# Nested conditional expert tiles and a single flush of the last tile in a routed mixture-of-experts kernel

**Profiler page.** The page is one execution under the profiler, slowest core; times in us unless marked ns, Lnnn a source line. Parts: engine busy times, 40 slices in busy tenths (PEclk is TensorE's granted clock), DMA queues, the critical chain, the costliest instruction groups (busy, mean ns, idle before and its releaser), DMA issues.

```text
span 489.2 us, 10704 instructions
## 1 busy us (share of the span) xinstructions
PE 391.3 (80%) x2531; PEld 271.8 (56%) x2532; DVE 277.9 (57%) x899; ACT 235.7 (48%) x490; POOL 168.3 (34%) x170
## 2 busy tenths in 40 slices
PE   5053799999999406298887999999999999999932
PEld 3032588777887202165554666666666666666522
DVE  1377678888885685467876444444544454443420
ACT  2120576776665526367675434444444444344420
POOL 2032438777765511134462221222122212212211
PEclk9657799999999756779999999999999999999986
DMA  8826367767765149933453665565566556557571
GB/s 244 249 73 225 86 212 262 262 232 235 249 233 173 43 109 318 367 68 61 91 86 70 108 110 99 88 118 105 87 103 112 101 88 113 107 89 100 105 78 13
DMA packets 91132, 69.35 MB, mean 142 GB/s; under 512 B 70683, under 2 KB 85932, under 8 KB 90616
## 3 DMA queue, kind: packets, MB, share of 16 engines
q1 hardware_dynamic: 82498, 55.35, 43.3%
q0 software_dynamic: 8032, 13.15, 14.2%
q10 hardware_dynamic: 576, 0.53, 0.4%
HBM read 42.24 MB, written 12.36 MB: 112 GB/s over the span
## 4 chain that ended last, share of the span: by engine, by line
PE 52%; DMA 12%; issue 11%; POOL 10%; DVE 7%; SPq 4%; ACT 2%; POOLq 0%; DVEq 0%; ACTq 0%
PE bank L1275 15%; PE bank L1276 15%; PE bank L1277 15%; DMA w_all<-in_x 6%; POOL routed_rows L533 4%; DMA both<-routed_rows 3%; DMA both<-both 2%; PE bank L1199 2%; POOL both L492 2%; PE bank L1284 2%; DVE both L1067 1%; POOL r_y L497 1%; POOL q_ L497 1%; DVE w_all L994 1%; POOL pw_idx L489 1%
## 5 line engine op out<-in xcount | busy, mean ns | idle before, releaser
L1275 PE MATMUL bank<-w_all,both 128*128 x576 | 175.7, 311 | 19.6 <-issue 13.2
L1276 PE MATMUL bank<-w_all,both 128*128 x576 | 177.2, 311 | 0.0
L1277 PE MATMUL bank<-w_all,both 128*128 x576 | 175.2, 310 | 0.0
L554 POOL DMA_INDIRECT out_rows<-both,tok x36 | 57.0, 1583 | 189.7 <-DVE both L1083 178.1
L1275 PEld LDWEIGHTS bank<-w_all,both 128*128 128x128 f16 x576 | 57.1, 99 | 51.6 <-issue 27.8
L696 ACT CAST both<-both 128x512 f16<-128x512 f32 x72 | 40.7, 565 | 86.6 <-DVE both L1062 68.0
L1067 DVE TENSOR_TENSOR both<-both 128x512 bf16<-128x512 f32 x72 | 50.6, 703 | 54.7 <-ACT both L696 54.7
L1062 DVE TENSOR_TENSOR both<-both,bank 128x512 f32<-128x512 f32 x72 | 44.3, 615 | 57.6 <-PE bank L1277 57.3
L1277 PEld LDWEIGHTS bank<-w_all,both 128*128 128x128 bf16 x576 | 57.2, 99 | 27.5 <-issue 1.7
L1276 PEld LDWEIGHTS bank<-w_all,both 128*128 128x128 f16 x576 | 57.1, 99 | 26.8 <-issue 1.7
L689 ACT ACTIVATE both<-bank 128x512 f32<-128x512 f32 x72 | 38.9, 540 | 48.4 <-PE bank L1277 48.4
(11 more groups left out here) (150 smaller groups left out, 485.2 us busy)
## 6 DMA issues: line engine op xcount, KB each, us to landing
w_all<-in_w_exp SPq DMA_DIRECT2D x16, 1008.0 KB, 5.3
w_all<-in_w_exp SPq DMA_DIRECT2D x2, 2688.0 KB, 18.2
both<-routed_rows SPq DMA_DIRECT2D x38, 129.0 KB, 2.1
both<-in_x_t SPq DMA_DIRECT2D x16, 128.0 KB, 2.5
w_all<-in_w_in SPq DMA_DIRECT2D x1, 1536.0 KB, 17.8
w_all<-in_x SPq DMA_DIRECT2D x1, 1536.0 KB, 27.1
both<-both SPq DMA_TRANSPOSE x72, 3.3
w_all<-in_c_w SPq DMA_DIRECT2D x1, 768.0 KB
```

The source lines that it names most:

```text
L554: nc.gpsimd.indirect_dma_start(out, bass.IndirectOffsetOnAxis(ap=tok[t.parity][:, 0:1], axis=0), yo[:, t.parity, :], None, compute_op=ALU. ...
L1275: mm(o, x_hi, w(w_hi, 0), start=first, stop=False)
L1276: mm(o, x_hi, w(w_lo, 1), start=False, stop=False)
L1277: return mm(o, x_lo, w(w_hi, 0), start=False, stop=last)
```

**Timings so far.**

| what | value |
|---|---|
| median of 3 runs | 489.49 us (489.04 to 491.52) |
| the profiled execution's own time | 491.07 us |
| its span in the trace | 489.2 us |
| TensorE matmuls, busy | 391.3 us, 80% of the span |
| TensorE weight loads, busy | 271.8 us, 56% |
| VectorE, busy | 277.9 us, 57% |
| ScalarE, busy | 235.7 us, 48% |
| GpSimd, busy | 168.3 us, 34% |
| granted TensorE clock, mean | 0.913 |
| scatter-adds of expert tiles (line 554) | 36 |

**Computes.**

```python
logits = jnp.einsum('th,eh->te', x, w_gate)
probs = jax.nn.softmax(logits, axis=-1)
topw, topi = jax.lax.top_k(probs, K)                 # E, K = 8, 2
topw = topw / jnp.sum(topw, axis=-1, keepdims=True)
g = jnp.einsum('th,eih->eti', x, w1)                 # I = 896
u = jnp.einsum('th,eih->eti', x, w3)
h = jax.nn.silu(g) * u
out = jnp.einsum('eti,ehi->eth', h, w2)
y = jnp.einsum('te,eth->th', comb, out)
```

**Patch.** The conditions of the expert tiles are entered one inside the other and all close together behind the last tile, on each of the five engines that use `tiles_needed`. On TensorE the flush of the last tile, which had one conditional copy for each possible count, is a single copy whose tile number is the count's register less one. Its wait on `yo_done` has to have the same form as the others, so VectorE raises that semaphore once before the expert tiles, and both readers of it count one more. VectorE's own last scaling keeps its conditional copies.

```diff
+class LastTile:
+    def __init__(self, n):
+        self.n = n
+
+    def at(self, scale=1, offset=0):
+        return self.n * scale + (offset - scale) if offset != scale else self.n * scale
...
 def tiles_needed(engine, n, body, last=NT):
-    for t in range(LEAST, last):
-        with engine.If(n > t):
+    with ExitStack() as nest:
+        for t in range(LEAST, last):
+            nest.enter_context(engine.If(n > t))
             body(Tile(t // 2, t % 2))
...
-                pool.wait_ge(yo_done, t.at(1, 1))
+                pool.wait_ge(yo_done, t.at(1, 2))
...
+            dve.sem_inc(yo_done, 1)
             rest_of_xs(Tile(0, 0))
...
-                if h == 0 and not t.is_first():
-                    pe.wait_ge(yo_done, t.at())
+                if h == 0:
+                    pe.wait_ge(yo_done, t.at(1, 1))
...
             tiles_needed(pe, n, expert_step)
-            for i in range(LEAST - 1, NT):
-                with pe.If(n == i + 1):
-                    t = Tile(i // 2, i % 2)
-                    e = expert_of(t)
-                    down(t, e, 0)
-                    down(t, e, 1)
+            last_tile = LastTile(n)
+            e = expert_of(last_tile)
+            down(last_tile, e, 0)
+            down(last_tile, e, 1)
```

**Predicted.** The last tile bounds the end: transposes, last products, scaling, scatter-add. Gains of 4.31 us issue and 0.7 us clock, 5.0 in sum, less 0.4 us closing jumps: 489.5 - 4.6 = 484.9 us, 8 times in 10 between 483.2 and 487.3.

**Outcome.** Run time went down by 0.68%.

The changed kernel takes 487.37 us (median of 14 runs, 485.09 to 489.59); the kernel before, run beside it, takes 490.71 us (14 runs, 488.79 to 493.02). The ratio is 0.9932, with a 95% interval of 0.9911 to 0.9953: 3.3 us less, between 2.3 and 4.4. The forecast was 4.6 us less and a time of 484.9 us; the measured time lies just above its range.

What follows compares the result with a forecast made beforehand.

Steps and rivals of the forecast that it cites:

- The main cause: TensorE's gap before the last products: skipped tiles, skipped flushes and the taken flush delay it; cutting them saves 4.31 us.
- eight branches: TensorE's last gap: three skipped tiles, four skipped flushes and the taken one, estimated at some 1 us each.
- the full 4.31 us: Between the transposes' landing at 472.24 us and TensorE's last products: all this issue time goes if remaining control takes under 4.
- The clock term of 0.7 us: Last products on TensorE: an earlier start may meet full clock, 1.37 us for a 2.74 us stretch; half counted, 0.7 us.
- The 0.4 us set aside for jumps that close the nest: End of the nested tile conditions: closing jumps were taken to cost 0.4 us of the gain.
- The scaling, the scatter-add and the stretch behind it: After the last products: VectorE's scaling, the scatter-add and the 6.0 us behind them were to stay.
- the skipped tiles of the other engines: On engines other than TensorE: skipped tiles lie in idle time, so no gain was counted.

Runs made afterwards that it cites:

- the one far jump: The changed kernel plus one never-entered condition on TensorE, between its tiles and its flush, over the eight old flush copies: 491.02 us, ratio 1.0030 to the kernel before.

**Why the direction was right and the gain too large.**

**The main cause holds.** The gain is the removal of TensorE's conditional flush copies from the stretch between its last but one and its last products. With the single flush alone the kernel gained the whole (ratio 0.9927 against 0.9932 of the full change); with the nest alone nothing (0.9990). Where the flush copies stood, TensorE came to its last products 4.31 us after the first transpose of the hidden activations had landed, both in the kernel before and in the one with the nest alone; without them it came 0.14 to some 0.3 us after.

**The cost was laid to the branches; it lies in the code behind them.** The prediction counted eight branches at about 1 us each. Seven small skipped conditions put back cost 1.1 us by the ratios, with intervals that overlap those of the changed kernel, and TensorE still stood at its wait when the transpose landed. One skipped condition over the eight old copies brought the stretch to 8.15 us and the kernel to 491.02 us, slower than before. Two 16 KB instruction blocks go with this: 12 on the first instruction queue before, with the nest alone and with the one far jump; 10 in the changed kernel and with the seven small conditions; 8 with the count fixed. In windows of half a microsecond, the blocks of the kernel before start in those at 468.0, 472.5 and 475.5 us, all in the last gap, whose end is at 476.55, and at 480.0, at the end of the last products; those of the changed kernel in those at 468.0 and 472.0. The Trainium skill's page "Runtime: NRT & Kernel Launch", section Instruction fetch mechanics, says that instructions come in 16 KiB blocks and that a taken branch to a block that is not at hand has to wait for it; the traces agree, with 0.16 MB in 10 blocks and these starts. That the wrong count did no harm was luck: the prediction took the whole stretch of issue as gone, whatever it was made of.

**The step that failed is the full 4.31 us.** The prediction let the skipped tile and the register load that remain take under 4 us, so that TensorE stands at its wait before the transposes land, and let these land when they had landed before, 3.97 us after the product before the gap (468.27 to 472.24 us). In four traces with the single flush (the change, the flush alone, and two kernels with the change's very instructions) the gap is 6.57, 4.58, 3.92 and 3.77 us, with 0, 0.60, 0.21 and 0 us of wait for the second transpose behind it: 4.91 us in the mean. With the flush copies it is 8.28 and 7.90, 8.09 in the mean. The difference is 3.2 us, not 4.31. Of the 1.1 us that are missing, in rounded figures, some 0.5 are first transposes that landed later (one of the four, the change's own, 6.43 us after the product before the gap), 0.3 the time from the landing to TensorE's start, 0.2 the wait for the second transpose, which the prediction left out, and 0.2 the gap before, shorter in the mean than in the one trace. In the last three of the four TensorE started some 0.3 us after the landing and not 0.14: that points to its own way through one fetched block being about as long as the transpose, where the prediction took it to be the shorter.

**Why the landing is late is shown in part.** With the count written into TensorE's program none of its instruction blocks is fetched in the gap, the last transposes land in at most 3.4 us, as 40 of them in the steady loop do, and the kernel takes 483.33 us, 3.3 us less than the changed kernel by the ratios (0.9864 against 0.9932). Some 0.8 us of that is idle time at the entry of the conditional tiles (1.0 us against 0.2). In three traces the next of TensorE's blocks began to come while the first transpose was on the way, and it took 6.03, 5.72 and 6.50 us (the change, the seven small conditions, the one far jump). In six others the next block began only after the landing, and it took 3.6 to 4.3 us. A late transpose meets the next block more easily, so this split alone does not say which delays which. Together with the fixed count it speaks for a fetch that costs twice: the sequencer waits for the block, and data transfers that are under way beside it land later. How the two meet in the DMA engines was not isolated.

**The clock term of 0.7 us did not come.** The prediction gave even odds that an earlier start would meet the full clock. In the four traces the clock had fallen to 0.50 in the gap or fell within the first microsecond of the last products. From the first of the last products to the scaling on VectorE, without the wait for the second transpose, it took 4.07, 4.88, 4.16 and 4.05 us, 4.3 in the mean; with the flush copies 3.83 and 3.96. That is 0.4 us lost, not 0.7 gained. With 16 filler products in the gap the clock stayed at 1.00 throughout and the kernel gained a further 2.1 us, so the term came with a busy engine, not with an earlier start. The term also met a wait that the prediction had not seen. It had both transposes in flight until 472.24 us; that is the first alone. The rows of the kernel before:

```profile
L462 SPq DMA_TRANSPOSE both<-both x2: 1209/1683/2157, 468.1 to 470.5; - x2
...
DMA to landing us min/median/max: 4.1/4.3/4.6
```

The second, issued at 470.49, landed at about 475.1 us. A first half begun at 472.4 and done in 1.37 us at the full clock (half of the 2.74 us that it took at 0.50) would have waited for it, as the second half did for 0.96 us with the filler.

**Sum.** 3.2 less 0.4 is 2.8 us from the traces, inside the measured 2.3 to 4.4. The 0.4 us set aside for jumps that close the nest was not needed: the nest closes on TensorE with a single unconditional branch, and with and without it the kernel has ratios of 0.9932 and 0.9927. The range was missed by less than 0.1 us, and for another reason: it started from 489.49 us, a median of 3 runs, where 14 runs have 490.71. From that, the forecast gain would have given 486.1, and a gain of 3.3 us lies inside the 2.2 to 6.3 us that the range stood for.

**What was rightly left out.** The scaling, the scatter-add and the stretch behind it did not change: 6.06 us from the end of the last scatter-add's span on GpSimd to the end, against 6.00 before. For the skipped tiles of the other engines there is the nest alone, with no gain that can be measured.

**What to carry to other kernels.**

A condition costs little where it skips little. What to count on a waiting path is how many 16 KB blocks of instructions its jumps leave behind: here one copy of a tail, addressed by a register, beat eight copies of which one is entered. When idle time put down to issue is removed, the next wait takes over, and it may end later than it did in the old trace; the gain is bounded by it. So look for the landing of every transfer that the work needs, not of the first alone. The clock that fell in the gap did not come back with a somewhat shorter gap; harmless work in the gap kept it up.

**What the runs showed of the hardware.**

- TensorE's instruction blocks and data transfers that are under way together go with late landings. Transposes of the last tile landed 3.4 us after issue at most with no block fetched for TensorE, and took up to 6.0 us (the changed kernel) and 6.5 us (one far jump) with blocks of 16 KB on the way. The issue of the first of them on SyncE took 1.3 us without and 2.5 us in the changed kernel.
- With the count fixed in TensorE's program the times lie closer together: 482.75 to 484.93 us in 6 runs, against 485.09 to 489.59 us in 14 runs of the changed kernel and 488.79 to 493.02 us in 14 of the kernel before. That the fetch is the reason is not shown.
- A single never-entered body behind a skipped condition made a kernel 4.8 us slower by the ratios.
- In the changed kernel TensorE's last product before the gap ends at 467.78 us; its granted clock was 1.00 from there to 470.5 us and 0.50 from 471.0 us on, to the start of the last products at 474.35. With the count fixed it was 0.96 in the microsecond from 470 us, in which the products started at 470.23, and 0.50 from 471 us on, while they ran.
